# A feed-forward, recurrent, feed-forward block: three edges reordered, and up products placed inside down products

**Profile.** How to read it: one execution, slowest core, us unless ns; L and a number is a source line. 1 busy time by engine, 2 the same in 40 slices (tenths; PEclk the granted TensorE clock), 3 DMA queues, 4 the chain that set the end, 5 groups by cost and what they waited for, 6 DMA issues and landing times.

```text
span 266.5 us, 9741 instructions
## 1 busy us (share of the span) xinstructions
PE 239.2 (90%) x3759; PEld 167.6 (63%) x3759; DVE 233.9 (88%) x745; ACT 221.2 (83%) x548; POOL 213.4 (80%) x387
## 2 busy tenths in 40 slices
PE   2769999999999998989999987669999999999983
PEld 2436677776777776655555543348677776687762
DVE  3897799999999998799999987696999999988773
ACT  3276999999999999779999864868999999999971
POOL 5579797987978877679999999999898989986131
PEclk9997999999999999999999999999999999999999
DMA  6990000000000000000000000000111211112114
GB/s 195 294 249 3 2 5 2 2 2 4 2 5 1 2 4 2 2 2 0 2 1 0 0 1 2 1 4 2 42 39 45 79 45 42 42 47 77 43 42 121
DMA packets 18046, 9.73 MB, mean 37 GB/s; under 512 B 592, under 2 KB 17872, under 8 KB 18000
## 3 DMA queue, kind: packets, MB, share of 16 engines
q1 hardware_dynamic: 18000, 9.11, 12.6%
HBM read 4.92 MB, written 4.19 MB: 34 GB/s over the span
## 4 chain that ended last, share of the span: by engine, by line
PE 49%; DVE 24%; POOL 9%; ACT 7%; issue 7%; DMA 2%; SPq 1%; POOLq 0%; DVEq 0%; ACTq 0%
PE Y L454 16%; PE U L414 9%; PE G L441 9%; PE U L415 8%; DVE hidden L629 5%; PE T L395 4%; DVE st L647 3%; POOL root L196 3%; DVE h_lo L595 3%; ACT h_hi L308 3%; DVE X L611 3%; DVE cand L619 2%; ACT U L302 2%; POOL inject L240 2%; DVE mv L563 2%
## 5 line engine op out<-in xcount | busy, mean ns | idle before, releaser
L595 DVE SCALAR_TENSOR_TENSOR h_lo<-h_hi,U 128x1024 f16<-128x1024 f16 x64 | 77.0, 1215 | 11.0 <-ACT h_hi L308 10.7
L302 ACT ACTIVATE U<-U 128x1024 f32<-128x1024 f32 x64 | 65.6, 1026 | 16.1 <-PE U L415 15.0
L222 POOL TENSOR_SCALAR xn<-X,neg_mean,rstd 128x128 f32<-128x128 f32 x160 | 69.7, 448 | 6.8 <-DVE rstd L570 4.2
L308 ACT ACTIVATE h_hi<-U 128x1024 f16<-128x1024 f32 x64 | 65.7, 1027 | 1.0
L454 PE MATMUL Y<-down_w,h_hi 128*128 128x128 f16 x512 | 60.9, 220 | 0.0
L454 PE MATMUL Y<-down_w_half,h_lo 128*128 128x128 f16 x512 | 60.6, 219 | 0.0
L414 PE MATMUL U<-xt_hi,up_w 128*128 128x512 f16 x128 | 50.1, 391 | 8.8 <-DVE h_lo L595 4.1
L196 POOL TENSOR_TENSOR root<-mv,half 128x8 f32<-128x8 f32 (+1 forms) x25 | 48.7, 1949 | 2.1
L454 PEld LDWEIGHTS Y<-down_w_half,h_lo 128*128 128x128 f16 x512 | 50.1, 98 | 0.0
L454 PEld LDWEIGHTS Y<-down_w,h_hi 128*128 128x128 f16 x512 | 49.3, 98 | 1.3
L415 PE MATMUL U<-xt_lo,up_w 128*128 128x512 f16 x128 | 50.0, 391 | 0.0
(11 more groups left out here) (80 smaller groups left out, 381.0 us busy)
## 6 DMA issues: line engine op xcount, KB each, us to landing
X<-in_L_attn_x SPq DMA_DIRECT2D x16, 256.0 KB, 5.5
out_x<-X SPq DMA_DIRECT2D x16, 256.0 KB, 2.7
up_raw<-in_L_ffn_w_up SPq DMA_DIRECT2D x1, 256.0 KB, 3.2
down_raw<-in_L_ffn_w_down SPq DMA_DIRECT2D x1, 256.0 KB, 4.2
gate_raw<-in_L_attn_Wh SPq DMA_DIRECT2D x1, 64.0 KB, 3.6
gate_raw<-in_L_attn_Wi SPq DMA_DIRECT2D x1, 64.0 KB, 3.4
gate_raw<-in_L_attn_Wf SPq DMA_DIRECT2D x1, 64.0 KB, 3.3
```

What stands on the lines that cost most here:

```text
L222: m = eng.tensor_scalar(xn[:, n % 2, t, :], X[:, c, :], neg_mean[l][:, c:c + 1], rstd[l][:, c:c + 1], ALU.add, ALU.mult)
L302: eng.activation(U[part][:], U[part][:], ACT.Gelu, scale=1.0 / XN_SPLIT).then_inc(gelu_done, 1)
L308: eng.mul(h_hi[:, F % 2, 2 * part:2 * part + 2, :], U[part][:], H_SPLIT).then_inc(h_hi_done, 1)
L595: vec.scalar_tensor_tensor(out=h_lo[:, F % 2, 2 * part:2 * part + 2, :], in0=h_hi[:, F % 2, 2 * part:2 * part + 2, :], scalar=-1.0 / H_SPL ...
```

**Old kernel.**

| | before |
|---|---|
| median of 3 runs | 269.42 us (269.13 to 271.91) |
| profiled execution, own time | 268.21 us |
| profiled execution, span | 266.5 us |
| PE busy | 239.2 us (90%) |
| DVE busy | 233.9 us (88%) |
| ACT busy | 221.2 us (83%) |
| POOL busy | 213.4 us (80%) |

**Task.**

```python
x = x + 0.5 * ffn(layernorm(x), w_up, w_down)
x = x + attn(layernorm(x), Wf, Wi, Wh)
x = x + 0.5 * ffn(layernorm(x), w_up, w_down)

def ternary_linear(x, w):            # used twice in ffn, with gelu between
    w_t = sign(w) * (abs(w) > 0.5 * mean(abs(w)))
    rms = sqrt(sum(x * x, axis=-1)) / sqrt(d)
    return (x / (rms + 1e-8)) @ w_t.T

def attn(x, Wf, Wi, Wh):             # computed with logs and an associative scan
    # h[t] = sigmoid(Wf x) h[t-1] + sigmoid(Wi x) g(Wh x), h[-1] = 0.5
    # g(z) = z + 0.5 for z >= 0, sigmoid(z) below
    ...
```

**Patch.** Start: x's second group is loaded ahead of the weights, the second weight limit and ternary weight come later on DVE, and the turn of group 1 stands between the two halves of the first up product; layer norm roots are taken group by group instead of in pairs. Edge to the recurrent pass: the rms of the last feed-forward group goes behind the first `inject` on Pool. Edge to the second feed-forward pass: the moments of its first four groups go to ScalarE, and half of the normalization of its first two groups as well. In its last groups: sums of squares by a maximum on DVE, the last group in chunks, its stores in halves, the last group but one scaled by ScalarE and added by Pool, and the up products' first half of the next group in the middle of the down products.

```diff
+BY_ACT = 4
-        def links(l):
-            singles = 4 if l == 0 else groups
-            return [(l, g, 1) for g in range(singles)] + [(l, g, 2) for g in range(singles, groups, 2)]
...
         def by_both(n):
-            return groups + 2 <= n < 2 * groups
+            return groups + 2 <= n < 2 * groups + 2
+        def diagonal_by_max(F):
+            return F >= 2 * groups - 4
+        def up_within_down(F):
+            return 2 * groups - 4 <= F < LAST
# sync
-                if g == 0:
+                if g == 1:
                     sp.dma_start(up_raw[:], ...)
-                if g == 1:
                     sp.dma_start(down_raw[:], w_down)
...
-            for g in range(groups):
+            for g in range(groups - 2):
                 sp.wait_ge(ffn_added, groups + g + 1)
                 sp.dma_start(x_dst[:, cols(g), :], X[:, cols(g), :])
+            sp.wait_ge(last_added, 1)
+            sp.dma_start(x_dst[:, tiles - 4:tiles - 2, :], X[:, tiles - 4:tiles - 2, :])
+            sp.wait_ge(pool_added, 1)
+            sp.dma_start(x_dst[:, cols(groups - 2), :], X[:, cols(groups - 2), :])
# pool
+            def ln_roots(l, g):
+                if l == 0 or g >= BY_ACT:
+                    ln_moments(l, g)
...
-                if 0 <= k - 2 < groups:
+                if 0 <= k - 2 < groups - 1:
                     rms_step(k - 2)
...
                     inject_step(r)
+                if s == groups:
+                    rms_step(groups - 1)
...
             rms_step(2 * groups - 1)
+            pool.wait_ge(scaled_done, 1)
+            eng.tensor_tensor(X[:, cols(groups - 2), :], X[:, cols(groups - 2), :], scaled, ALU.add)
# scalar
+            def last_moments(g):
+                act.wait_ge(mv_done[2], g + 1)
+                eng.activation(mv[2][:, cols(g), 2], mv[2][:, cols(g), 1], ACT.Copy, bias=LN_EPS * RMS_EPS ** 2,
+                               scale=RMS_EPS ** 2)
+                eng.mul(neg_mean[2][:, cols(g)], mv[2][:, cols(g), 0], -1.0)
+            def scale_rows(F):
+                ...
+                for t in range(TILES):
+                    m = eng.activation(scaled[:, t, :], down_of(F)[:, t, :], ACT.Identity, scale=y_scale[:, F % 4, t:t + 1])
...
                 h_high(F, 0)
-                gelu(F, 1)
-                h_high(F, 1)
-                if F not in (0, groups):
+                if F < LAST:
+                    gelu(F, 1)
+                    h_high(F, 1)
+                else:
+                    for c in range(2):
+                        gelu_chunk(c)
+                        h_high_chunk(c)
+                if F not in (0, groups) and not diagonal_by_max(F - 1):
                     sum_squares(F - 1)
...
                     rnn_moments(r + 5)
+                elif r - 11 < BY_ACT:
+                    last_moments(r - 11)
...
-            sum_squares(2 * groups - 1)
+            scale_rows(LAST - 1)
+            act.wait_ge(last_added, 2)
+            eng.dma_start(x_dst[:, tiles - 2:tiles, :], X[:, tiles - 2:tiles, :])
# tensor
             up(0, 0)
+            turn(1)
+            pe.wait_ge(limit_done, 2)
             up(0, 1)
-            turn(1)
...
             for k in range(1, groups):
-                up(groups + k, 0)
+                if not up_within_down(groups + k - 1):
+                    up(groups + k, 0)
                 if k + 1 < groups:
                     turn(2 * groups + k + 1)
                 up(groups + k, 1)
                 gram(groups + k - 1)
-                down(groups + k - 1)
+                if up_within_down(groups + k):
+                    down(groups + k - 1, range(0, 2))
+                    up(groups + k + 1, 0)
+                    down(groups + k - 1, range(2, TILES))
+                else:
+                    down(groups + k - 1)
# vector
+            def shift_last(g):
+                dve.wait_ge(rstd_done[2], g + 1)
+                vec.tensor_tensor(shift[2][:, cols(g)], neg_mean[2][:, cols(g)], rstd[2][:, cols(g)], ALU.mult)
+            def sum_squares(F):
+                ...
+                vec.tensor_reduce(ssq[:, F % 2, :], gram_of(F)[:, :, 0:HALF], AXIS.X, ALU.max)
...
             weight_limits(0)
-            weight_limits(1)
             first_norm()
             ternary_below(0)
             ternary(0)
+            scales(0, 1)
             low_part(0)
-            scales(1, *links(0)[1])
+            stats(0, 2)
+            mean_var(0, 2)
+            weight_limits(1)
             ternary_below(1)
             ternary(1)
             halve_down()
...
-                if 29 <= s <= 2 * groups:
-                    scales(s - 29, *links(2)[s - 29])
...
-                    if F > 0:
-                        h_low(F, 0)
-                    h_low(F, 1)
+                    h_low(F, 0)
+                    if s == 2 * groups:
+                        scales(2, s - 29)
+                    if F < LAST:
+                        h_low(F, 1)
+                        if F >= 1 and diagonal_by_max(F - 1):
+                            sum_squares(F - 1)
+                    else:
+                        h_low_chunk(0)
+                        sum_squares(F - 1)
+                        h_low_chunk(1)
+                        sum_squares(F)
                     finish_ffn(k, q)
                 later_stats(s)
                 if 0 <= r - 1 < groups:
                     add_rnn(r - 1)
+                if 29 <= s < 2 * groups:
+                    scales(2, s - 29)
+                if 29 <= s < 31:
+                    shift_last(s - 29)
```

More of the change, by code:

```diff
@@ L49, in build_macaron @@
         ones = sb("ones", [P, P])
-        half = sb("half", [P, 4 * TILES])
+        half = sb("half", [P, TILES, 2])
         minus_half = sb("minus_half", [P, TILES])
@@ L66, in build_macaron @@
         neg_mean = [sb(f"neg_mean{l}", [P, tiles]) for l in range(3)]
-        shift = sb("shift", [P, tiles])
+        shift = [None, sb("shift1", [P, tiles]), sb("shift2", [P, 2 * TILES])]
         rstd = [sb(f"rstd{l}", [P, tiles]) for l in range(3)]
         var_eps = sb("var_eps", [P, 2, TILES])
-        root = [sb(f"root{l}", [P, 2, 2 * TILES, 2]) for l in range(3)]
-        den = [sb(f"den{l}", [P, 2, 2 * TILES]) for l in range(3)]
+        root = [sb(f"root{l}", [P, 2, TILES, 2]) for l in range(3)]
+        den = [sb(f"den{l}", [P, 2, TILES]) for l in range(3)]
         xn = sb("xn", [P, 2, TILES, d])
@@ L100, in build_macaron, with gram_of, down_of @@
         O = G
+        LAST = 2 * groups - 1
+        scaled = cand[:, 0, :].rearrange("p (t d) -> p t d", d=d)
+        def gram_of(F):
+            return T[:].rearrange("p (t e) -> p t e", e=P) if F == LAST else G
+        def down_of(F):
+            return U01[:, 0, :].rearrange("p (t d) -> p t d", d=d) if F == LAST else Y[:, F % 2]
         total = [G[:, 0, 0:1], U23[:, 1, 0:1]]
@@ L185, in gram_constants, with ln_moments @@
                     pool.wait_ge(mask_done, n + 1)
[L187 to L191, removed]
+            def ln_moments(l, g):
+                pool.wait_ge(mv_done[l], g + 1)
+                eng.tensor_scalar(mv[l][:, cols(g), 2], mv[l][:, cols(g), 1], RMS_EPS ** 2, LN_EPS * RMS_EPS ** 2,
                                   ALU.mult, ALU.add).then_inc(var_set[l], 1)
-                eng.tensor_scalar(neg_mean[l][:, cols(first, w)], mv[l][:, cols(first, w), 0], -1.0, 1.0,
+                eng.tensor_scalar(neg_mean[l][:, cols(g)], mv[l][:, cols(g), 0], -1.0, 1.0,
                                   ALU.mult, ALU.mult).then_inc(var_set[l], 1)
[L195 to L199, removed]
+            def ln_roots(l, g):
+                if l == 0 or g >= BY_ACT:
+                    ln_moments(l, g)
+                pool.wait_ge(var_set[l], 2 * (g if l == 0 else g + 1))
+                eng.tensor_tensor(root[l][:, g % 2], mv[l][:, cols(g), 1:3], half[:], ALU.pow).then_inc(root_done[l], 1)
+                pool.wait_ge(root_done[l], g + 1)
+                eng.tensor_tensor(den[l][:, g % 2], root[l][:, g % 2, :, 0], root[l][:, g % 2, :, 1],
                                   ALU.add).then_inc(den_done[l], 1)
@@ L203, in first_roots @@
                 pool.wait_ge(var_first, 1)
-                eng.tensor_tensor(root[0][:, 0, 0:TILES, :], mv[0][:, cols(0), 1:3], half[:, 0:2 * TILES].rearrange("p (t e) -> p t e", e=2),
-                                  ALU.pow).then_inc(root_done[0], 1)
+                eng.tensor_tensor(root[0][:, 0], mv[0][:, cols(0), 1:3], half[:], ALU.pow).then_inc(root_done[0], 1)
             def rnn_scales(g):
@@ L211, in rnn_scales @@
                 pool.wait_ge(rstd_done[1], g + 1)
-                eng.tensor_tensor(shift[:, cols(g)], neg_mean[1][:, cols(g)], rstd[1][:, cols(g)],
-                                  ALU.mult).then_inc(shift_done, 1)
+                eng.tensor_tensor(shift[1][:, cols(g)], neg_mean[1][:, cols(g)], rstd[1][:, cols(g)],
+                                  ALU.mult).then_inc(shift_done[1], 1)
             def norm(n):
```

(120 more changed lines are left out.)

45 lines of the change are left out of this document (27 added, 18 removed).

**Predicted.** PE (5.45 us a feed-forward group) and DVE (3.5 us a recurrent group) bound the unchanged stretches; Pool the second feed-forward hand-over. Terms 4.0, 1.6, 1.0 and 1.6 sum to 8.2 us, giving 261.2, shaded to 261.6 us; range 258.8 to 265.2.

**After the run.** Run time went down by 2.6%.

| | before | after |
|---|---|---|
| median | 269.36 us (4 runs, 269.13 to 271.91) | 262.93 us (4 runs, 262.14 to 263.23) |
| profiled execution, own time | 268.21 us | 263.04 us |
| profiled execution, span | 266.5 us | 261.3 us |
| PE, DVE, ACT, POOL busy | 90, 88, 83, 80% | 91, 90, 85, 83% |

The ratio is 0.9736, interval 0.9673 to 0.9798: faster by 6.4 us. That the clock makes this difference was not tried.

A forecast was written before the change was run, and what follows sets the result against it.

The forecast's parts named there:

- four edges: Start, hand-over to the recurrent pass, hand-over to the second feed-forward pass, and end: 1.6, 1.0, 4.0 and 1.6 us, sum 8.2 us.
- the start: First feed-forward groups: first norm not behind second weight limit, group 1 turned earlier, second ternary weight later; 1.6 us back.
- the end: Last groups: PE idle of 0.4 and 0.8 us, some 0.5 us of squares, half a 1.1 us add go; 1.6 us.
- the edge into the second feed-forward pass: Hand-over set by Pool: four rounds' moments and half of two normalizations go to ScalarE, 4 x 0.56 + 2 x 0.87 = 4.0 us.
- the DVE wait that goes with it: Second feed-forward hand-over: DVE stops waiting for Pool's root ahead of the first h_lo, 1.30 us of idle.
- The way to the other side that was feared: ScalarE's halves wait for DVE's shift, rounds stay 5.5 us; up-weight load costs 0.5, Pool's add 1.3: about 271 us; slower 0.03.
- One ground given for the start: At the start, the first norm no longer stands behind the second weight limit; part of the 1.6 us.
- The edge into the recurrent pass: Hand-over to the recurrent pass: a 0.98 us rstd leaves the chain ahead of the last rms; 1.0 us.
- the stores: At the end, the last add and store are halved and spread; counted within the end's 1.6 us.

**Why the prediction was right, and where some of its steps were not.**

The forecast was 261.6 us, from four edges that would bring 1.6, 1.0, 4.0 and 1.6 us, less a little. Measured were 262.93 us for 269.36 us before, 6.4 us less; the two traces show 5.2 us of it, and the rest is that the traced execution of the kernel before was a short one. The sum counted 8.2 us: the two edges between the passes came out within 0.2 us of their terms, and the start and the end fell short.

**The main cause is the edge into the second feed-forward pass, as forecast.** Put into the old kernel alone, this edge took it from 269.30 to 264.41 us, 4.9 of the 6.4 us; in the traces, of that kernel as of the changed one, it is worth 3.8 of the 5.2 us. The prediction summed it as 4.0 us of work taken from Pool and gave the DVE wait that goes with it no price. The size held and the make-up did not quite: with only DVE's order changed there, so that the first h_lo no longer stands behind a reciprocal that waits for Pool's root (and the low part of that group comes earlier), the old kernel took 267.00 us for 269.05 us; and with the moments and norm halves given back to Pool the changed kernel took 266.19 us, 3.3 us more. In the traces of both kernels the order is worth 1.4 us and the work 2.4 us. Pool's work is the larger part; that the order would bring anything once Pool has been relieved was not tried. The Trainium skill, "Trainium Architecture — The Big Picture", section "Inside one NeuronCore", says that each engine has an instruction stream of its own and that they synchronize only through semaphores; the gain from an order within DVE's queue alone, 1.4 us by the trace and 2 us by the medians, agrees with it.

That Pool was the one to relieve shows in its round there: 5.5 us before, 3.96 us after, with no gap in either. The way to the other side that was feared, ScalarE's half of a norm waiting for DVE so that the rounds stay at 5.5 us, did not come. The Trainium skill's "GPSIMD Engine Reference", section "Elementwise — side-by-side cycle accounting", gives 1.96 times DVE's time for an add of 2048 f32 columns; here Pool's product of 512 columns took 1.27 us and DVE's add of 512 columns, with one operand from PSUM, 0.66 us, 1.92 times.

**The step that failed is the start, counted as 1.6 us back.** The first residual add did come 1.2 us sooner (up to 1.9 us in three more kernels with the same start), but at the 14th group the pass stood 0.7 us behind the old kernel. The changed kernel takes statistics three groups ahead instead of four, so its last set falls one step later, into a step that also has a whole set of the recurrent pass; that DVE step took 6.51 us without a gap, against 5.73 us before, and the next one waited 0.42 us for Pool's root. With the old look-ahead restored from group 8 on, the late drift went, but the step with two sets of statistics came early, took 6.51 us there, and the kernel took 262.56 us: no gain shown. With the roots in pairs from group 4 it took 265.00 us. So the start is largely borrowed: work put off on an engine that has no slack until the pass ends. The look-ahead as the reason is shown by the step times; that no other order would keep the lead was not tried.

One ground given for the start was wrong as well. The first norm was to come earlier, as it no longer stands behind the second weight limit. It began at 8.38 us, for 8.50 us before, because the up weights are now loaded behind x's second group. DVE in the timeline of the changed kernel, then PE:

```profile
7.83 0.23 DVE L592 TENSOR_SCALAR limit<-G 128x1 f32<-128x1 f32 x2 [1.38 <-PE G L425]
...
8.38 1.11 DVE L644 TENSOR_SCALAR xn<-X,mv,rstd 128x128 f32<-128x128 f32 x4
```

```profile
17.36 0.38 PE L458 MATMUL U<-xt_hi,up_w 128*128 128x512 f16 x1 [2.83 <-DVE h_lo L654]
```

The wait for the up weights' total (1.38 us) took the place of the second limit. Group 1's first up product came at 17.36 us for 18.11 us, and it now waits for h_lo where it waited for xt_lo. Its idle time there grew by the chance of this execution, in which PE was done with group 0 sooner: its eight up products came 0.22 us apart, and in the kernel before 0.43 us apart, though the granted clock of the stretch from 10 to 15 us is given as 1.00 in both. With the same start and the up products at their old place they came 0.43 us apart, PE then waited 1.31 us, and the first add came 1.6 us sooner. From 18.0 to 21.4 us, behind 3 us with 0.64 us of PE work, the clock granted to the changed kernel was 0.51, the level of 1.2 GHz; in that other execution, behind 3 us with 1.69 us of PE work, it was 1.00 in the same stretch, the level of 2.4 GHz.

**The edge into the recurrent pass, counted as 1.0 us, brought 1.2 us:** the pass stood 0.7 us late ahead of it and 0.5 us early behind it. Four further kernels with this change gained 1.2 us there too, two without it nothing. The rms of the last group now starts directly behind the inject and the rstd follows it. POOL in the timeline of the changed kernel:

```profile
109.58 1.28 POOL L254 TENSOR_TENSOR inject<-sig_i,cand 128x512 f32<-128x512 f32 x1 [2.44 <-DVE cand L691]
110.80 1.01 POOL L243 TENSOR_TENSOR rms<-ssq,half 128x4 f32<-128x4 f32 x1
111.91 0.19 POOL L246 TENSOR_SCALAR rms_den<-rms 128x4 f32<-128x4 f32 x1
112.18 1.01 POOL L223 TENSOR_TENSOR rstd<-var_eps,minus_half 128x4 f32<-128x4 f32 x1
```

**The end, counted as 1.6 us, brought 0.9 us, and the stores are the term that was mis-sized.** PE's two waits of 0.4 and 0.8 us went (one of 0.29 us is new, further ahead), the last gram follows the down products without a gap, and one reduction of 0.42 us stands where four ScalarE operations took 0.9 us. Both waits as they stood, PE in the timeline of the kernel before:

```profile
253.79 0.39 PE L414 MATMUL U<-xt_hi,up_w 128*128 128x512 f16 x1 [0.41 <-DVE h_lo L595]
...
258.77 0.30 PE L433 MATMUL G<-off_diag,ident 128*64 128x256 bf16 x2 [0.80 <-DVE h_lo L595]
```

The last add ended at 257.95 us (256.82 + 1.13) for 263.78 us (262.66 + 1.12), 5.8 us sooner where the 11th group's was 4.3 us sooner: 1.5 us, about the forecast. But from there to the end of the span are 3.35 us, where they were 2.72 us. The last three issues in the changed kernel's timeline:

```profile
257.46 0.37 SPq L174 DMA_DIRECT2D out_x<-X  x1
257.94 0.42 SPq L176 DMA_DIRECT2D out_x<-X  x1
257.98 0.44 ACTq L419 DMA_DIRECT2D out_x<-X  x1
```

They carry 128, 256 and 128 KB and are issued within 0.5 us, so half a megabyte leaves together at the end, where 256 KB did before. The two 128 KB stores took these times from issue to landing, by the list of transfers on the page:

```profile
out_x<-X SPq DMA_DIRECT2D x1, 128.0 KB, 1.9
out_x<-X ACTq DMA_DIRECT2D x1, 128.0 KB, 2.9
```

The later half took as long as a whole group's store elsewhere (2.8 us). That the crowding costs the 0.6 us is argued from these rows; it was not tried by itself, nor was the other queue, ScalarE's, from which the later half leaves.

The up products inside the down products, the part of the change that stands in its title, are worth no more than a few tenths: without them the kernel took 263.11 us. PE does the same work in either order. Where they stand inside, a wait of 0.40 us ahead of the last up product is gone and one of 0.29 us has come some 12 us earlier; the longer of the old waits, ahead of the last gram, stays away without them too.

**What to carry to other kernels.**

At an edge between passes, look first for the engine whose round is the longest and move its small operations away; then look for an operation in another engine's queue that waits for that engine without need, since its place alone can be worth a third or more of the gain (here 1.4 of 3.8 us by the traces, with Pool still loaded). A start made faster by putting off work is a loan: find the step where the work comes due, and whether that engine has a gap in it. Splitting the last stores need not help where they all leave at the same moment: here 3.35 us passed behind the last add, where it had been 2.72 us.

**What was not expected of the hardware.**

A root on Pool costs by its columns more than by its call: 4 columns took 1.01 us, 8 took 1.65 us and 16 took 2.91 us, so about 0.16 us a column and 0.38 us beside. Taking two groups' roots together therefore saves little, some 0.4 us a pair and the small operations around it, and it makes the first group wait for the second one's statistics (1.71 us with pairs from the fifth group on).
